# Layer 0 of a two-layer graph network: 104 edge slots a tile in place of 128, and both biases on two reserved slot rows of the scatter

## The chip, the core and the metric

One core of a Trainium2 chip runs the whole program in one launch. The metric is the device time in microseconds (us). The engines are TensorE (PE, with its weight loads as PEld), VectorE (DVE), ScalarE (ACT), GpSimd (POOL) and SyncE (SP), which issues most of the DMAs.

## What is computed

The graph has 50000 nodes with 128 features and 75000 edges: 25000 between random nodes and one self loop for each node, sorted by destination. Two graph layers follow each other, each with a residual and a layer norm. The change is in layer 0:

```python
h = x @ W_neigh.T + b_neigh
h_src = h[src]                       # src, dst of this layer: edge_index[1], edge_index[0]
edge_feats = abs(h[dst] - h_src)
new_h = concat([h_src, edge_feats]) @ W_edge.T + b_edge
seg_sum = segment_sum(new_h, dst, N)
cnt = segment_sum(ones, dst, N)
s = (h + seg_sum) / max(cnt, 1)
z = concat([x, s]) @ W_lin.T + b_lin
x1 = layernorm(x + z)
```

Layer 1 aggregates with degree weights and gates three branches by sigmoids. Its computation is the same before and after.

## The kernel before, in words

**Setup.** The nodes lie in 391 tiles of 128, padded to 392, which are worked in 98 groups of four (TG = 4). Ahead of the layers the kernel sorts the 25000 edges that are no self loops by tile. "Placing" (DVE builds one-hots at L832, PE multiplies at L1407, ACT copies at L1742 and L1748) makes dense columns, and a sort by rank (PE L1470 to L1492, DVE L907 to L929, ACT L1812 and L1813, POOL L641) gives every tile a table of up to 128 slots: the index of the edge's other node (idx0) and its own node within the tile (loc0). A tile with more edges than slots would send the whole program to a general path (`If general > 0`). In this input the fullest tile has 91 such edges. Beside placing, POOL splits the two bias rows into three bf16 pieces each (L620 to L631, a chain in which each step waits for the one before). POOL also computes the inverse square roots of the degrees (L647), the last 92 columns of them after the sort, and only then starts to gather.

**Layer 0**, for group g, on five queues that each run an order written out by hand:

- POOL gathers the rows of x for four tiles, one indirect DMA of 128 rows a tile (L696), three groups ahead, and then raises the variance of group g-1 to the power -1/2 (L704). A tiny instruction (L694) stands ahead of the gathers of the loops.
- SP loads for group g+3 the slots' own nodes, broadcast to all partitions (locb, L466), and the tile's rows of x (xg, L470), stores the results (h1 at L494, h2 at L500, each after a wait for DVE or ACT), waits until PE is done with the scatter, and loads x transposed for group g+2 (L484).
- PE: payloads of g (L1589 and L1592), transposes of the gathered rows of g+1 (L1567), own rows of g+1 spread to the slots (L1576), bias products (L1601) and x products (L1603) of g into banks 6 and 7, edge products of g+1 (L1583), and the scatter of g (L1617), which adds one-hot times payload to the second half of each tile's 256 columns.
- DVE: one-hots of g+1 (L967), residual and statistics of g-1 (L1121, L1125), gather indices of g+3 (L962), scales of g-2 (L1143 to L1146, which wait for POOL's power), differences of g+1 (L1113), the result rows (L1152 to L1155), means (L1134, L1136), the transposed one-hots of g+2 (L974).
- ACT: second half of z times 1/count (L1837), copies out of PSUM (L1830), scaled rows (L1862).

In a product the operand named second in the profile is the one that is loaded as weights, and the first one streams past it. A product of fp32 operands is two passes, each with its own weight load, so eight instructions for four tiles; a transpose is one. The bias products are two bf16 products of 512 columns that open the accumulation in the two banks:

```python
for b in (6, 7):
    mm(bank(b), bias_on[0:96, :], bias_p[0:96]..., start=True, ...)
for t in range(TG):
    mm(psum[:, 3072 + 256 * t:3072 + 256 * (t + 1)], xT[s][:, t, :], wz[:], start=False, ...)
```

Of the kernel before, what the change touches and what calls it, by code (L numbers as in the profile page):

```python
# [14 lines left out]
def build(nc, x_d, xT_d, src_d, srcc_d, dst_d, dstc_d, nextc_d, wn_d, bn_d, we_d, be_d, wl_d, bl_d,  # L15
# [22 lines left out]
    HALF = 2048  # L38
    EPS = 1e-5
    BP = 3  # L40
# [5 lines left out]
    rows_d = nc.dram_tensor("rows_scratch", (1, NPAD), f16).ap()  # L46
# [4 lines left out]
    with ctx:  # L51
# [50 lines left out]
        bias_p = sb("bias_p", [P, 2, 2 * D], bf16)  # L102
        bias_mask = sb("bias_mask", [P, 3])
        bias_on = sb("bias_on", [P, P], bf16)
# [92 lines left out]
        ohT = sb("ohT", [P, TG, P])  # L197
# [5 lines left out]
        locb = sb("locb", [P, 2, TG * P], f16)  # L203
# [22 lines left out]
        gxT = sort_area[:, 0:512].rearrange("p (t n) -> p t n", t=TG)  # L226
        resid = (res, s2T)
        bias_cur = hd[:].rearrange("p t n -> p (t n)").rearrange("p (a n) -> p a n", a=2)
        bias_hi = s1T[:].rearrange("p t n -> p (t n)")[:, 0:2 * D].bitcast(bf16).rearrange("p (a n) -> p a n", a=2)
        bias_t = s2T[:].rearrange("p t n -> p (t n)")[:, 0:2 * D]  # L230
# [29 lines left out]
        bsplit = sem("biases_split")  # L260
# [157 lines left out]
        def _(sp):  # L418
# [25 lines left out]
            for b in range(NB4):  # L444
                n = min(P, NT - b * P)
                sp.dma_start(rows_d[0:1, b * P * P:(b * P + n) * P].rearrange("i (t p) -> t (i p)", p=P),
                             statT[0:n, b, :]).then_inc(rows_st, 16)
# [15 lines left out]
            def l0_load(g, s):  # L463
                if not (isinstance(g, int) and g < 2):
                    sp.wait_ge(ohT_rdy, g - 1)
                sp.dma_start(locb[:, s, :], rows_d[0:1, bass.ds(g * (P * TG), P * TG)].broadcast_to([P, P * TG])).then_inc(rl[s], 16)  # L466
# [18 lines left out]

            def l0_step(g, s):
# [22 lines left out]
            l0_loadT(1, 1)  # L509
            acc_load(acc0_d, D, 0, 0)  # L510
# [50 lines left out]
        def _(pool):  # L561
# [11 lines left out]
            nc.gpsimd.memset(bias_p[:], 0.0)  # L573
# [34 lines left out]
            bs.link(nc.gpsimd.tensor_tensor(bias_mask[:, 0:2], ident[:, 0:2], ident[:, 32:34], ALU.add))  # L608
            bs.link(nc.gpsimd.tensor_tensor(bias_mask[:, 0:2], bias_mask[:, 0:2], ident[:, 64:66], ALU.add))
# [7 lines left out]
            left = bias_f  # L617
            for j in range(BP):
                at = slice(32 * j, 32 * j + 32)
                bs.link(nc.gpsimd.tensor_copy(bias_hi, left[:]))  # L620
                bs.link(nc.gpsimd.tensor_scalar(bias_t[at], bias_hi[at, 1, :], bias_mask[at, 1:2], None, ALU.mult))
                for half in range(2):
                    last = nc.gpsimd.tensor_scalar(bias_p[at, half, :], bias_hi[at, 0, :], bias_mask[at, 0:1], None, ALU.mult)
                bs.link(last)
                for half in range(2):
                    last = nc.gpsimd.tensor_tensor(bias_p[at, half, :], bias_p[at, half, :], bias_t[at], ALU.add)
                bs.link(last)
                if j + 1 < BP:
                    bs.link(nc.gpsimd.tensor_tensor(bias_cur, left[:], bias_hi, ALU.subtract))
                    left = bias_cur  # L630
            nc.gpsimd.tensor_scalar(bias_t[:, 0:1], bias_mask[:, 0:1], 0.0, None, ALU.mult).then_inc(bsplit, 1)  # L631
# [59 lines left out]
            def gathers(g, s, table, width, sems, ready):  # L691
# [1300 lines left out]
```

## Time and profile before

| | |
|---|---|
| median of 3 runs | 1826.36 us (1825.12 to 1827.54) |
| the profiled execution | 1833.45 us |
| its span, first to last instruction | 1831.7 us |
| mean granted PE clock in it | 0.942 |
| layer 0, first to last bias product | 409.7 to 1096.4 us |
| PE busy over the span | 90% |

The times of the runs are those of the program on the device. The span is read from the profile of one further execution. A line of the timeline merges equal neighbours: start, time from the first start to the last end, engine, line, tiles, shapes and how many. PE's ends are modelled and overlap the next start, so the pace is read from start to start. Brackets hold the engine's idle time ahead and what ended it.

### The profile page before, as it was taken

The numbers are of one execution on the slowest core, as the hardware profiler recorded it, in microseconds if no ns is written. First come the engines' busy times: TensorE is split into PE (matmuls) and PEld (weight loads), VectorE is DVE, ScalarE is ACT, GpSimd is POOL, SyncE is SP. The second block draws the span as 40 slices with busy tenths as digits, with TensorE's granted clock in tenths as the row PEclk, the third lists the DMA queues.
The fourth block names the chain that finished last, engine by engine and source line by source line (L and its number), as shares of the span: only waits on it lengthen the run. The fifth ranks groups of instructions, "written<-read, shape, count | busy, mean of one in ns | idle before, by whom it ended". The sixth has DMA issues, their size and how long they took to land.

```text
span 1831.7 us, 49184 instructions
## 1 busy us (share of the span) xinstructions
PE 1656.1 (90%) x11360; PEld 1333.9 (73%) x11360; DVE 1570.9 (86%) x7632; ACT 1226.7 (67%) x3705; POOL 1356.0 (74%) x1545
## 2 busy tenths in 40 slices
PE   2456999949999999999999995999999999999996
PEld 1333555538888888888888885888888888888884
DVE  9997999958777777777777775999999999999997
ACT  2443666615666666666666663888888888888887
POOL 8201999987777777777777755788888888888883
PEclk8556999969999999999999997999999999999998
DMA  1000000016788778878777854445454544444452
GB/s 43 0 0 1 0 0 0 0 46 152 189 186 189 177 191 183 190 181 190 183 192 180 188 150 115 124 122 139 123 137 125 133 127 132 130 129 133 127 133 69
DMA packets 366376, 220.27 MB, mean 120 GB/s; under 512 B 31902, under 2 KB 345801, under 8 KB 366342
## 3 DMA queue, kind: packets, MB, share of 16 engines
q1 hardware_dynamic: 340323, 193.73, 41.9%
q0 software_dynamic: 25088, 25.85, 5.9%
q10 hardware_dynamic: 931, 0.30, 0.1%
q8 instruction: 13, 0.21, 0.1%
q14 instruction: 21, 0.17, 0.0%
HBM read 168.26 MB, written 77.10 MB: 134 GB/s over the span
## 4 chain that ended last, share of the span: by engine, by line
PE 51%; DVE 17%; POOL 11%; issue 10%; ACT 8%; DVEq 1%; ACTq 1%; DMA 0%; POOLq 0%; SPq 0%
PE psum L1603 8%; ACT sort_area L1927 6%; POOL src_oh L641 6%; PE psum L1688 5%; PE psum L1617 4%; PE psum L1583 4%; PE psum L1576 4%; PE psum L1589 4%; PE psum L1592 4%; PE psum L1681 4%; PE psum L1674 4%; POOL dinv L647 3%; DVE nat_area L1253 3%; DVE sort_area L1264 3%; DVE place_oh L832 2%
## 5 line engine op out<-in xcount | busy, mean ns | idle before, releaser
L696 POOL DMA_INDIRECT gx<-h_scratch,gidx x392 | 435.4, 1111 | 119.6 <-issue 104.4
L696 POOL DMA_INDIRECT gx<-in_x,gidx x392 | 420.5, 1073 | 118.1 <-issue 92.1
L1916 ACT ACTIVATE sort_area<-psum,gates 128x128 f32<-128x128 f32 x1176 | 314.8, 400 | 3.2
L1253 DVE SCALAR_TENSOR_TENSOR nat_area<-psum,vec 128x128 f16<-128x128 f32 x1176 | 255.6, 287 | 0.9 <-PE psum L1688 0.7
L641 POOL TENSOR_SCALAR src_oh<-iota,sort_s 128x128 f16<-128x128 f32 x200 | 125.0, 631 | 113.7 <-ACT sort_s L1804 113.7
L1701 PE MATMUL psum<-sort_area,ident 128*128 128x512 f32 x392 | 186.5, 598 | 6.6 <-ACT sort_area L1916 6.6
L1603 PE MATMUL psum<-wz,xT 128*128 128x256 f32 x784 | 185.2, 378 | 0.0
L1603 PEld LDWEIGHTS psum<-wz,xT 128*128 128x128 f32 x784 | 148.3, 189 | 30.2
L1830 ACT ACTIVATE s1T<-psum 128x512 f32<-128x512 f32 x196 | 117.1, 598 | 70.8 <-PE psum L1592 52.7
L1674 PE MATMUL psum<-oh,gx 128*128 128x128 f32 x784 | 152.7, 277 | 3.9 <-DMA gx<-h_scratch,gidx 3.9
L1681 PE MATMUL psum<-own,h1g 128*128 128x128 f32 x784 | 152.7, 277 | 0.0
L1837 ACT ACTIVATE p<-psum,rc 128x128 f32<-128x128 f32 x392 | 112.1, 368 | 41.4 <-PE psum L1617 41.4
L1688 PEld LDWEIGHTS psum<-wk,xT 128*128 128x128 f32 x784 | 103.6, 193 | 45.9 <-issue 45.9
L1617 PEld LDWEIGHTS psum<-s1T,oh 128*128 128x128 f32 x784 | 102.9, 192 | 46.5 <-issue 46.4
L1688 PE MATMUL psum<-wk,sort_area 128*128 128x128 f32 x784 | 113.1, 287 | 18.1 <-DVE sort_area L1264 15.5
L1830 ACT ACTIVATE hd<-psum 128x512 f32<-128x512 f32 x98 | 58.6, 598 | 101.6 <-PE psum L1583 101.6
L1674 PEld LDWEIGHTS psum<-oh,gx 128*128 128x128 f32 x784 | 119.8, 193 | 4.2 <-issue 4.2
L967 DVE TENSOR_TENSOR oh<-iota,loc 128x512 f32<-128x512 f32 x98 | 67.8, 692 | 63.5 <-PE psum L1617 63.4
L1688 PEld LDWEIGHTS psum<-wk,sort_area 128*128 128x128 f32 x784 | 94.9, 191 | 36.0 <-DVE sort_area L1264 36.0
L736 POOL TENSOR_TENSOR rstd_o<-vare,minus_half 128x4 f32<-128x4 f32 x98 | 103.2, 1053 | 23.3 <-DVE vare L1305 21.1
L1681 PEld LDWEIGHTS psum<-own,h1g 128*128 128x128 f32 x784 | 120.0, 193 | 0.1
L704 POOL TENSOR_TENSOR rstd_o<-vare,minus_half 128x4 f32<-128x4 f32 x98 | 102.5, 1046 | 21.1 <-DVE vare L1136 18.8
(370 smaller groups left out, 4576.5 us busy)
## 6 DMA issues: line engine op xcount, KB each, us to landing
h_scratch<-h2g SPq DMA_DIRECT2D x97, 258.0 KB
xg<-in_x SPq DMA_DIRECT2D x97, 256.0 KB
xT<-in_xT SPq DMA_DIRECT2D x97, 256.0 KB
h_scratch<-h1g SPq DMA_DIRECT2D x97, 256.0 KB
h1g<-h_scratch SPq DMA_DIRECT2D x97, 256.0 KB
out<-sort_area SPq DMA_DIRECT2D x97, 256.0 KB, 2.2
h2g<-h_scratch SPq DMA_DIRECT2D x49, 258.0 KB
locb<-rows_scratch SPq DMA_DIRECT2D x98, 128.0 KB
```

What stands on the lines that cost most here:

```text
L641: nc.gpsimd.tensor_scalar(src_oh[:, c, :], iota[:], sort_s[:, s, c, 1:2], None, ALU.is_equal).then_inc(s_src, 1)
L696: nc.gpsimd.indirect_dma_start(out=gx[:, s, t, 0:width], out_offset=None, in_=table, in_offset=bass.IndirectOffsetOnAxis(ap=gidx[:, s, t:t ...
L1253: last = v.scalar_tensor_tensor(dot_junk[:, k, t, :], bank(2 + 3 * s + k)[:, t * P:(t + 1) * P], 0.0, vec[:, k * D:(k + 1) * D], ALU.max, ...
L1603: mm(psum[:, 3072 + 256 * t:3072 + 256 * (t + 1)], xT[s][:, t, :], wz[:], start=False, stop=True, skip_group_check=True)
L1617: last = mm(z2(t), oh[:, s, t, :], pay[:, t, :], start=False, stop=True, skip_group_check=True)
L1674: mm(o, gx[:, s, t, :], oh[:, s, t, :], start=(t == 0), stop=True, skip_group_check=True)
L1681: last = mm(o, h1g[:, s, t, :], own2[:], start=False, stop=True, skip_group_check=True)
L1688: last = mm(bank(2 + 3 * s + k)[:, t * P:(t + 1) * P], src[:, t, :], wk[:, k, :], start=(t == 0), stop=True, skip_group_check=True)
L1701: last = mm(bank(2 + 3 * s), ident[:], ay[:, k].rearrange("p t n -> p (t n)"), start=(k == 0), stop=(k == 1))
L1830: return a.activation(dst, bank(b).rearrange("p (t n) -> p t n", t=TG), func)
L1837: last = a.activation(p2[:, t, :], psum[:, 3072 + 256 * t + D:3072 + 256 * (t + 1)], ACT.Copy, scale=rc[:, bass.ds(TG * g + t, 1)])
L1916: last = a.activation(ay[:, k, t, :], bank(2 + 3 * s + k)[:, t * P:(t + 1) * P], ACT.Relu, scale=gates[:, k, t:t + 1])
```

## The change

Layer 0 works with SL = 104 slots a tile. The stored slot table, its broadcast, the gathers, the transposes, the differences and the edge products have 104 rows or columns a tile; the products take 104 (and 4 x 104 = 416) streamed columns, or weights of 104 columns. The check for too many edges asks for more than 104. The bias products and POOL's splitting go. Slot row 104 of the one-hots is all ones, set once by ACT, and row 105 holds each node's max(count, 1). Their payload rows are the biases, written once by DVE, so that the scatter, which now contracts over 106 rows, adds the constant bias and count times b_lin in the half that is divided by the count. The counts are transposed by PE, copied by ACT, stored to DRAM by SP and loaded for each group into row 105 (l0_loadC), behind the load of x transposed. PE's scatter waits for that load. The first product into each of banks 6 and 7 is now an x product with start=True.

```diff
+    SL = 104
+    SK = SL + 2
     EPS = 1e-5
-    BP = 3
...
-    rows_d = nc.dram_tensor("rows_scratch", (1, NPAD), f16).ap()
+    rows_d = nc.dram_tensor("rows_scratch", (1, NT * SL), f16).ap()
+    cnt_d = nc.dram_tensor("counts_scratch", (1, NPAD), f32).ap()
...
-        gxT = sort_area[:, 0:512].rearrange("p (t n) -> p t n", t=TG)
+        gxT = sort_area[:, 0:TG * SL].rearrange("p (t n) -> p t n", t=TG)
+        cntT = sort_area[:, 512:1024].rearrange("p (b n) -> p b n", b=4)
+        dTs = dT[:].rearrange("p t n -> p (t n)")[:, 0:TG * SL].rearrange("p (t n) -> p t n", t=TG)
+        hds = hd[:].rearrange("p t n -> p (t n)")[:, 0:TG * SL].rearrange("p (t n) -> p t n", t=TG)
         resid = (res, s2T)
-        bias_cur = hd[:].rearrange("p t n -> p (t n)").rearrange("p (a n) -> p a n", a=2)
-        bias_hi = s1T[:].rearrange("p t n -> p (t n)")[:, 0:2 * D].bitcast(bf16).rearrange("p (a n) -> p a n", a=2)
-        bias_t = s2T[:].rearrange("p t n -> p (t n)")[:, 0:2 * D]
...
-                sp.dma_start(rows_d[0:1, b * P * P:(b * P + n) * P].rearrange("i (t p) -> t (i p)", p=P),
-                             statT[0:n, b, :]).then_inc(rows_st, 16)
+                sp.dma_start(rows_d[0:1, b * P * SL:(b * P + n) * SL].rearrange("i (t p) -> t (i p)", p=SL),
+                             statT[0:n, b, 0:SL]).then_inc(rows_st, 16)
...
-                sp.dma_start(locb[:, s, :], rows_d[0:1, bass.ds(g * (P * TG), P * TG)].broadcast_to([P, P * TG])).then_inc(rl[s], 16)
+                sp.dma_start(locb[:, s, :], rows_d[0:1, bass.ds(g * (SL * TG), SL * TG)].broadcast_to([P, SL * TG])).then_inc(rl[s], 16)
...
+            def l0_loadC(g, s):
+                sp.dma_start(oh[SL + 1:SK, s, :, :], cnt_d[0:1, bass.ds(g * (P * TG), P * TG)].rearrange("o (t n) -> o t n", t=TG)).then_inc(cntl[s], 16)
...
                     l0_loadT(g + 2, s)
+                    l0_loadC(g + 2, s)
...
             l0_loadT(1, 1)
+            sp.wait_ge(cnt_sb, 1)
+            for b in range(NB4):
+                n = min(P, NT - b * P)
+                sp.dma_start(cnt_d[0:1, b * P * P:(b * P + n) * P].rearrange("i (t p) -> t (i p)", p=P),
+                             cntT[0:n, b, :]).then_inc(cnt_st, 16)
+            sp.wait_ge(reserved, 1)
+            sp.wait_ge(cnt_st, 16 * NB4)
+            l0_loadC(0, 0)
+            l0_loadC(1, 1)
             acc_load(acc0_d, D, 0, 0)
             l0_load(2, 0)
             acc_load(acc0_d, D, 1, 0)
...
-            left = bias_f
-            for j in range(BP):
-                at = slice(32 * j, 32 * j + 32)
-                bs.link(nc.gpsimd.tensor_copy(bias_hi, left[:]))
-                bs.link(nc.gpsimd.tensor_scalar(bias_t[at], bias_hi[at, 1, :], bias_mask[at, 1:2], None, ALU.mult))
-                for half in range(2):
-                    last = nc.gpsimd.tensor_scalar(bias_p[at, half, :], bias_hi[at, 0, :], bias_mask[at, 0:1], None, ALU.mult)
-                bs.link(last)
-                for half in range(2):
-                    last = nc.gpsimd.tensor_tensor(bias_p[at, half, :], bias_p[at, half, :], bias_t[at], ALU.add)
-                bs.link(last)
-                if j + 1 < BP:
-                    bs.link(nc.gpsimd.tensor_tensor(bias_cur, left[:], bias_hi, ALU.subtract))
-                    left = bias_cur
-            nc.gpsimd.tensor_scalar(bias_t[:, 0:1], bias_mask[:, 0:1], 0.0, None, ALU.mult).then_inc(bsplit, 1)
+            nc.gpsimd.tensor_scalar(bias_at[:, 0, :], bias_f[:, 0, D:2 * D], ident[:, SL:SL + 1], None, ALU.mult)
+            bs.link(nc.gpsimd.tensor_scalar(bias_tmp[:], bias_f[:, 0, 0:D], ident[:, SL + 1:SK], None, ALU.mult))
+            nc.gpsimd.tensor_tensor(bias_at[:, 0, :], bias_at[:, 0, :], bias_tmp[:], ALU.add).then_inc(brow_rdy, 1)
+            nc.gpsimd.tensor_scalar(bias_at[:, 1, :], bias_f[:, 1, 0:D], ident[:, SL + 1:SK], None, ALU.mult).then_inc(brow_rdy, 1)
...
-                    nc.gpsimd.indirect_dma_start(out=gx[:, s, t, 0:width], out_offset=None, in_=table,
-                                                 in_offset=bass.IndirectOffsetOnAxis(ap=gidx[:, s, t:t + 1], axis=0),
+                    nc.gpsimd.indirect_dma_start(out=gx[0:rows, s, t, :], out_offset=None, in_=table,
+                                                 in_offset=bass.IndirectOffsetOnAxis(ap=gidx[0:rows, s, t:t + 1], axis=0),
                                                  bounds_check=last_node, oob_is_err=False).then_inc(sems[s], 16)
...
-                    gathers(g + 3, 1 - s, x_d, D, gat, gidx_rdy)
+                    gathers(g + 3, 1 - s, x_d, SL, gat, gidx_rdy)
...
-            L(v.tensor_scalar(junk[:, 0, 0:ND], rank0[:], float(P) - 0.5, None, ALU.is_gt))
+            L(v.tensor_scalar(junk[:, 0, 0:ND], rank0[:], float(SL) - 0.5, None, ALU.is_gt))
...
-                v.tensor_tensor(oh[:, s], iota[:].unsqueeze(1).broadcast_to([P, TG, P]),
-                                loc0[:, bass.ds(g * TG, TG)].unsqueeze(2).broadcast_to([P, TG, P]), ALU.is_equal).then_inc(oh_rdy, 1)
+                v.tensor_tensor(oh[0:SL, s], iota[0:SL].unsqueeze(1).broadcast_to([SL, TG, P]),
+                                loc0[0:SL, bass.ds(g * TG, TG)].unsqueeze(2).broadcast_to([SL, TG, P]), ALU.is_equal).then_inc(oh_rdy, 1)
...
+            dve.wait_ge(reserved, 1)
             l0_onehots(0, 0)
-            dve.wait_ge(bsplit, 1)
-            v.scalar_tensor_tensor(wz[:, 0:D], wsum[:], okv[:, 0:1], wz[:, 0:D], ALU.mult, ALU.add)
-            L(v.scalar_tensor_tensor(bias_mask[:, 2:3], bias_mask[:, 1:2], okv[:, 0:1], bias_mask[:, 0:1], ALU.mult, ALU.add))
-            v.tensor_scalar(bias_on[:], ones[:], bias_mask[:, 2:3], None, ALU.mult).then_inc(l0w_rdy, 1)
+            dve.wait_ge(brow_rdy, 2)
+            v.scalar_tensor_tensor(pay[96:P], bias_at[96:P, 1, :].unsqueeze(1).broadcast_to([P - 96, TG, D]), okv[96:P, 0:1],
+                                   bias_at[96:P, 0, :].unsqueeze(1).broadcast_to([P - 96, TG, D]), ALU.mult, ALU.add)
+            v.scalar_tensor_tensor(wz[:, 0:D], wsum[:], okv[:, 0:1], wz[:, 0:D], ALU.mult, ALU.add).then_inc(l0w_rdy, 1)
...
-            L(v.tensor_scalar(slot_f[:], n_out[:], okv[:, 0:1], 1.0, ALU.add, ALU.max))
-            L(v.reciprocal(rc[:], slot_f[:]))
+            v.tensor_scalar(cnt[:], n_out[:], okv[:, 0:1], 1.0, ALU.add, ALU.max).then_inc(cnt_rdy, 1)
+            dve.wait_ge(cnt_rdy, 1)
+            L(v.reciprocal(rc[:], cnt[:]))
...
-                v.tensor_tensor(dT[:], gxT, bank(2).rearrange("p (t n) -> p t n", t=TG),
+                v.tensor_tensor(dTs, gxT, bank(2)[:, 0:TG * SL].rearrange("p (t n) -> p t n", t=TG),
...
             pe.wait_ge(l0w_rdy, 1)
             pe.wait_ge(statT_sb, 1)
+            pe.wait_ge(cnt_rdy, 1)
+            pe.wait_ge(both_sb, 2)
+            for b in range(NB4):
+                n = min(P, NT - b * P)
+                last = nc.tensor.transpose(bank(5)[0:n, P * b:P * (b + 1)], cnt[:, b * P:b * P + n], ident[:])
+            last.then_inc(cnt_ps, 1)
...
-                    last = nc.tensor.transpose(bank(1)[:, t * P:(t + 1) * P], gx[:, s, t, :], ident[:])
+                    last = nc.tensor.transpose(bank(1)[:, t * SL:(t + 1) * SL], gx[0:SL, s, t, :], ident[0:SL, 0:SL])
...
-                    last = mm(bank(2)[:, t * P:(t + 1) * P], xg[:, s, t, :], ohT[:, t, :], start=True, stop=True)
+                    last = mm(bank(2)[:, t * SL:(t + 1) * SL], xg[:, s, t, :], ohT[:, t, :], start=True, stop=True)
...
-                mm(bank(3), wnT[:], dT[:].rearrange("p t n -> p (t n)"), start=True, stop=True).then_inc(hd_ps, 1)
+                mm(bank(3)[:, 0:TG * SL], wnT[:], dTs.rearrange("p t n -> p (t n)"), start=True, stop=True).then_inc(hd_ps, 1)
...
-                    mm(bank(4)[:, t * P:(t + 1) * P], dT[:, t, :], wsum[:], start=(t == 0), stop=True, skip_group_check=True)
+                    mm(bank(4)[0:SL, t * P:(t + 1) * P], dTs[:, t, :], wsum[:], start=(t == 0), stop=True, skip_group_check=True)
...
-                    last = mm(bank(4)[:, t * P:(t + 1) * P], hd[:, t, :], wabs[:], start=False, stop=True, skip_group_check=True)
+                    last = mm(bank(4)[0:SL, t * P:(t + 1) * P], hds[:, t, :], wabs[:], start=False, stop=True, skip_group_check=True)
...
-                for b in (6, 7):
-                    mm(bank(b), bias_on[0:96, :], bias_p[0:96].rearrange("p a n -> p (a n)"), start=True, stop=True, skip_group_check=True)
                 for t in range(TG):
-                    mm(psum[:, 3072 + 256 * t:3072 + 256 * (t + 1)], xT[s][:, t, :], wz[:], start=False, stop=True, skip_group_check=True)
-
-            def scatter(g, s):
+                    mm(psum[:, 3072 + 256 * t:3072 + 256 * (t + 1)], xT[s][:, t, :], wz[:], start=(t % 2 == 0), stop=True, skip_group_check=True)
+
+            def scatter(g, s, half):
                 pe.wait_ge(oh_rdy, g + 1)
+                pe.wait_ge(cntl[s], 16 * (g // 2 + 1) if half is None else half * 16)
...
-                    last = mm(z2(t), oh[:, s, t, :], pay[:, t, :], start=False, stop=True, skip_group_check=True)
+                    last = mm(z2(t), oh[0:SK, s, t, :], pay[0:SK, t, :], start=False, stop=True, skip_group_check=True)
...
-                copy4(pay[:], 4).then_inc(pay_sb, 1)
+                a.copy(pay[0:SL], bank(4)[0:SL].rearrange("p (t n) -> p t n", t=TG)).then_inc(pay_sb, 1)
...
-                copy4(gxT, 1).then_inc(gxT_sb, 1)
+                a.copy(gxT, bank(1)[:, 0:TG * SL].rearrange("p (t n) -> p t n", t=TG)).then_inc(gxT_sb, 1)
...
-                copy4(hd[:], 3, ACT.Abs).then_inc(hd_sb, 1)
+                a.activation(hds, bank(3)[:, 0:TG * SL].rearrange("p (t n) -> p t n", t=TG), ACT.Abs).then_inc(hd_sb, 1)
...
+            act.wait_ge(s_done, ND)
+            a.copy(oh[96:P].rearrange("p s t n -> p (s t n)"), ident[96:P, SL:SL + 1].broadcast_to([P - 96, 2 * TG * P])).then_inc(reserved, 1)
+            act.wait_ge(cnt_ps, 1)
+            rest = NT % P
+            countT = bank(5).rearrange("p (b n) -> p b n", b=4)
+            a.copy(cntT[:, 0:NT // P, :], countT[:, 0:NT // P, :])
+            a.copy(cntT[0:rest, NT // P, :], countT[0:rest, NT // P, :]).then_inc(cnt_sb, 1)
```

## Rows read from the trace of the kernel before

**Rows 1.** The page: busy time, share of the span, instructions, by engine
```profile
PE 1656.1 (90%) x11360; PEld 1333.9 (73%) x11360; DVE 1570.9 (86%) x7632; ACT 1226.7 (67%) x3705; POOL 1356.0 (74%) x1545
```
**Rows 2.** A window of layer 0: busy by engine, PEclk, DMA share, GB/s
```profile
700.00:800.00 100.00, 99.41 (x682) 87.16 (x681) 77.17 (x338) 63.03 (x155) 77.28 (x86) 1.00 0.80 186
```
**Rows 3.** Timeline of PE over one group: start, duration, line (in us)
```profile
714.23 0.60 PE L1567 MATMUL psum<-ident,gx 128*128 128x128 f32 x4
714.67 1.06 PE L1576 MATMUL psum<-ohT,xg 128*128 128x128 f32 x8
715.56 0.60 PE L1601 MATMUL psum<-bias_p,bias_on 96*128 96x512 bf16 x2
716.00 1.89 PE L1603 MATMUL psum<-wz,xT 128*128 128x256 f32 x8
717.73 1.02 PE L1583 MATMUL psum<-dT,wnT 128*128 128x512 f32 x2
718.58 1.05 PE L1617 MATMUL psum<-s1T,oh 128*128 128x128 f32 x8
719.47 1.06 PE L1589 MATMUL psum<-wsum,dT 128*128 128x128 f32 x8
...
721.26 0.60 PE L1567 MATMUL psum<-ident,gx 128*128 128x128 f32 x4
```
**Rows 4.** The bias products by line: durations in ns, first and last start
```profile
L1601 PE MATMUL psum<-bias_p,bias_on x196: 376/377/381, 409.7 to 1096.4; 96*128 96x512 bf16 x196
```
**Rows 5.** Timeline of the setup: fp32 weight loads behind a product of 76 columns
```profile
19.92 0.34 PE L1367 MATMUL psum<-td,row 128*128 128x76 f32 x2
19.92 0.19 PEld L1367 LDWEIGHTS psum<-td,row 128*128 128x128 f32 x1 [0.24 <-issue]
20.03 0.30 PEld L1374 LDWEIGHTS psum<-order_sum,ones 128*128 128x128 f32 x2
```
**Rows 6.** Timeline of POOL and DVE in a steady group
```profile
707.34 1.04 POOL L704 TENSOR_TENSOR rstd_o<-vare,minus_half 128x4 f32<-128x4 f32 x1
...
708.64 0.16 DVE L1143 TENSOR_TENSOR rstd_n<-rstd_o,dinv 128x4 f32<-128x4 f32 x1
...
708.82 0.18 POOL L694 TENSOR_TENSOR spare<-ones 1x1 f32<-1x1 f32 x1 [0.43 <-DVE gidx L962]
...
709.02 0.69 DVE L1113 TENSOR_TENSOR dT<-sort_area,psum 128x512 f32<-128x512 f32 x1
```
**Rows 7.** Timeline of POOL: two starts of a group, with no wait between
```profile
794.46 0.18 POOL L694 TENSOR_TENSOR spare<-ones 1x1 f32<-1x1 f32 x1
...
800.96 0.18 POOL L694 TENSOR_TENSOR spare<-ones 1x1 f32<-1x1 f32 x1
```
**Rows 8.** Lines of POOL, window 794.5 to 800.9: the gathers of that group
```profile
L696 POOL DMA_INDIRECT gx<-in_x,gidx x4 | 4.1, 1032 | 1.1 <-issue 1.1
```
**Rows 9.** The page: costliest groups, the gathers of layer 0
```profile
L696 POOL DMA_INDIRECT gx<-in_x,gidx x392 | 420.5, 1073 | 118.1 <-issue 92.1
```
**Rows 10.** Timeline of POOL: the last step of the bias chain
```profile
57.97 0.55 POOL L631 TENSOR_SCALAR s2T<-bias_mask 128x1 f32<-128x1 f32 x1
```
**Rows 11.** DVE's placing one-hots by line, window 39 to 59
```profile
L832 DVE TENSOR_TENSOR place_oh<-iota,sort_area 128x512 f16<-128x512 f32 x27 | 21.2, 859 | 0.0
```
**Rows 12.** The same, window 71 to 85
```profile
L832 DVE TENSOR_TENSOR place_oh<-iota,sort_area 128x512 f16<-128x512 f32 x24 | 14.5, 687 | 0.0
```
**Rows 13.** Timeline of the start of layer 0
```profile
374.96 17.25 POOL L647 TENSOR_TENSOR dinv<-dinv,minus_half 128x12 f32 x2
...
382.51 3.00 SPq L446 DMA_DIRECT2D rows_scratch<-statT  x4
...
389.36 1.05 SPq L466 DMA_DIRECT2D locb<-rows_scratch  x2
...
392.85 0.49 DVE L974 TENSOR_SCALAR ohT<-locb,part 128x512 f32<-128x512 f16 x1 [5.13 <-DMA locb<-rows_scratch]
...
412.76 1.05 PE L1617 MATMUL psum<-s1T,oh 128*128 128x128 f32 x8
```

More of the change, by code:

```diff
@@ L101, in build @@
         bias_f = sb("bias_f", [P, 2, 2 * D])
-        bias_p = sb("bias_p", [P, 2, 2 * D], bf16)
-        bias_mask = sb("bias_mask", [P, 3])
-        bias_on = sb("bias_on", [P, P], bf16)
+        bias_at = sb("bias_at", [P, 2, D])
+        bias_tmp = sb("bias_tmp", [P, D])
+        cnt = sb("cnt", [P, NT])
         vec_row = sb("vec_row", [1, 4 * D + 3])
@@ L196, in build @@
         tile_hi = oh[:].rearrange("p s t n -> p (s t n)")[:, 0:CB * NT // 2].bitcast(f16).rearrange("p (c n) -> p c n", c=CB)
-        ohT = sb("ohT", [P, TG, P])
+        ohT = sb("ohT", [P, TG, SL])
         xT = [sb(f"xT{s}", [P, TG, P])[:] for s in range(2)]
@@ L202, in build @@
         s2T = sb("s2T", [P, TG, P])
-        locb = sb("locb", [P, 2, TG * P], f16)
+        locb = sb("locb", [P, 2, TG * SL], f16)
         p2 = sb("p2", [P, TG, D])
@@ L259, in build @@
         b_chain = sem("bias_steps")
-        bsplit = sem("biases_split")
+        brow_rdy = sem("bias_rows_masked")
+        reserved = sem("reserved_slots_set")
+        cnt_rdy = sem("counts_ready")
+        cnt_ps = sem("counts_transposed")
+        cnt_sb = sem("counts_copied")
+        cnt_st = sem("counts_stored")
+        cntl = [sem(f"l0_counts_loaded{s}") for s in range(2)]
         bcol_w = sem("bias_columns_widened")
@@ L572, in _ @@
             nc.gpsimd.memset(minus_half[:], -0.5)
-            nc.gpsimd.memset(bias_p[:], 0.0)
             nc.gpsimd.memset(bias_f[:], 0.0)
@@ L607, in _ @@
             pool.wait_ge(consts, 3)
-            bs.link(nc.gpsimd.tensor_tensor(bias_mask[:, 0:2], ident[:, 0:2], ident[:, 32:34], ALU.add))
-            bs.link(nc.gpsimd.tensor_tensor(bias_mask[:, 0:2], bias_mask[:, 0:2], ident[:, 64:66], ALU.add))
             pool.wait_ge(wload, 16 * 18)
@@ L689, in _, with gathers @@
                     pool.wait_ge(g_sct, 16 * k + 16)
-            def gathers(g, s, table, width, sems, ready):
+            def gathers(g, s, table, rows, sems, ready):
                 pool.wait_ge(ready, g + 1)
@@ L712, in _ @@
             for g in range(3):
-                gathers(g, g % 2, x_d, D, gat, gidx_rdy)
+                gathers(g, g % 2, x_d, SL, gat, gidx_rdy)
             for g in range(4):
@@ L738, in _ @@
             for g in range(3):
-                gathers(g, g % 2, h1_d, D, gat1, gidx1)
+                gathers(g, g % 2, h1_d, P, gat1, gidx1)
             def l1_step(g, s4):
                 if not (isinstance(g, int) and g + 3 >= NG):
-                    gathers(g + 3, 1 - s4 % 2, h1_d, D, gat1, gidx1)
+                    gathers(g + 3, 1 - s4 % 2, h1_d, P, gat1, gidx1)
                 if not (isinstance(g, int) and g == 0):
@@ L1627, in l0_step @@
                     edge_products(g + 1)
-                scatter(g, s)
+                scatter(g, s, half)
             transposes(0, 0, None)
```

## The prediction

> **What bounds the kernel now.** I read the page first: over the whole span PE is the busiest engine, DVE comes next [rows 1]. That is an average over a setup, layer 0 and layer 1, so I went to the windows. [...] Then PE's timeline over one group. The reader should take start to start: four transposes 0.44 us, own rows 0.89, bias products 0.44, x products 1.73, edge products 0.85, scatter 0.89, the two payload products together 1.79, in all 7.03 us (721.26 less 714.23), with no gap [rows 3]. Over layer 0 the first bias product starts at 409.7 and the last pair at 1096.1 (its second at 1096.4); over 97 intervals that is 7.08, so the steady 7.03 holds nearly everywhere [rows 4]. What PE loses per group is therefore gained 97 times, until another engine is next. So the last views to read are those of the next engine, POOL.
>
> **PE's terms, per group.** The bias products go: 716.00 less 715.56, 0.44 us [rows 3]. The edge products stream 416 columns in place of 512: 0.85 times 96/512 is 0.16. Transposes and own rows stream 104 columns in place of 128, twelve instructions at 0.111 us. If the pace goes by streamed columns, they give 12 x 0.111 x 24/128 = 0.25. But each has its own weight load of 128 columns, and the setup shows what this costs: three fp32 loads of 128 columns stand at 19.92, 20.03 and 20.14 (the second of the pair in 20.03 + 0.30 ends at 20.33 and takes 0.19), 0.11 apart, although the products between them have 76 or 2 columns [rows 5]. A load costs 0.11 us whatever is streamed, so I book nothing here and keep 0.25 as the upper bound. Payloads have weights of 104 columns but still stream 128, the scatter still has weights and streams of 128, and x products stream 256 at 0.216 each: nothing. PE's sum is 0.44 + 0.16 = 0.60 us, a period of 6.43. The bounds are 0.60 and 0.85 (6.18). [...]
>
> **POOL, the next engine.** Its four gathers, the power and the tiny instruction fill 6.50 us when it waits for nobody (794.46 to 800.96) [rows 7]. In the steady group it waits 0.43 us for the indices [rows 6], so it has only that much to give. The trace has no gather of fewer than 128 rows. One takes 1.032 us in that group [rows 8] and 1.073 in the mean of the page [rows 9]. Unchanged, POOL's period is 6.50, or 6.50 + 4 x 0.041 = 6.66 at the mean. Proportional to rows a gather would be 1.032 x 104/128 = 0.84, and the period 6.50 - 4 x 0.19 = 5.7. The first end is the nearer, because it is the only one with a row, so I take a gather at 0.98 to 1.03. POOL then asks for 6.3 to 6.5 and PE for 6.43.
>
> **What is late next.** DVE's scales wait for POOL's power. It ends at 708.38 and the scales start at 708.64 [rows 6]: the slack is 0.26 us. The differences start at 709.02 and end at 709.71, and PE's edge products, which need them, start at 710.70 (717.73 less a period) [rows 3]: 0.99 later. With a period 0.60 shorter and gathers as long as now, the power ends 0.60 later relative to the scales, which uses the 0.26 up and delays the differences by 0.34; and of the 0.99 the bias products' 0.44 go. 0.21 is left for the signal between the engines, so this chain is on the edge. Because both limits sit at 6.4 to 6.5, I take 6.47, a gain of 0.56 a group, 97 times: 54 us. DVE's own work shrinks a little (two operations of 512 columns to 416, 0.1 us) and at 77% of 7.03 it is 5.4 us, below every case.
>
> **Setup.** POOL's bias chain, which ends at 58.5 [rows 10], works beside DVE's placing. With it, 27 placing steps take 20 us (0.74 each) [rows 11]; without it 24 take 14 us (0.58) [rows 12]. The placing chain (DVE, PE, ACT) is the only work of that stretch, so 27 x 0.16 = 4 us are gained, perhaps 5 with the DVE work ahead of it; below, nothing, if the difference is the stage's own start. The four new POOL steps of 128 x 128 end long before. I take 4.
>
> **The added work, at the start of layer 0.** POOL's last powers end at 392.21 (374.96 + 17.25), and the gathers start only then, so everything here has until about 392 to finish for free [rows 13]. ACT's fill of 32 rows x 1024 comes after the flag; ACT has no other work there. DVE's first one-hots wait for it, and behind them stand its scaled weights and the counts; DVE then idles 5.13 us until 392.85, which is their cover. DVE's payload rows (512 columns, 0.7 us as the differences of that size) use the same cover; two small operations go. PE's four transposes of the counts and ACT's copies take the place of nothing and end near 388. SP stores the counts behind the first two loads of xT: four stores took 3.00 us of issue before, and the last of them to the next load about 3.9 (385.5 to 389.36); a locb load then took 3.5 (389.36 to 392.85). So from 391.4: 394.4, 398.3, and the counts are in row 105 at about 402. The first scatter starts at 412.76. SP's queue is blocked meanwhile; behind it stands locb of group 2, used at about 410, which lands near 403. All at nothing, with 8 to 10 us of cover; if that were gone it would cost once, not per group. In the loop SP has one more issue (0.5 us at most, half of the pair in rows 13) behind the load of xT, of 2 KB, and the scatter needs it two periods later, after the x products that already need xT. The DMA engines go from 0.80 to about 0.80 x 7.03/6.47 = 0.87, less the smaller locb. At nothing too, with its rival below.
>
> **Sum.** 54 + 4 = 58 us, less 2 that I set aside for hitches, which slack absorbed until now: 56. The profiled execution takes 1833.45 us (span 1831.7), so its like would be 1777; it lies 7 above the median of the runs, 1826.36, and I forecast 1770 for that.
>
> **Rivals.**
> 1. PE's pace goes by streamed columns and gathers get shorter by a fifth: PE 6.18, POOL 5.7. 97 x 0.85 = 82, and 4: 1740. Rows 5 speak against the first half, nothing for or against the second. 0.13.
> 2. Gathers keep 1.073 and POOL, DVE and PE get in each other's way through the power, the scales and the differences, or DMA at 0.87 delays landings: a period of 6.6 to 6.8. At 6.7, 97 x 0.33 = 32, and 4: 1790, from 1780 on. For it speaks the slack of 0.26 us in rows 6, against it that POOL held 6.50 in rows 7 with everybody waiting for it. 0.16.
> 3. The scatter waits for the counts in each group, being behind 512 KB on SP's queue, and gives back most of the gain: 1800 to 1825. Against it: at 186 GB/s [rows 2] 512 KB are 2.8 us, and two periods are 13. 0.03.
> 4. Slower: a gather of 104 rows takes POOL longer than one of 128. The place is L696; POOL's period is 6.50 plus 4 times what one takes beyond 1.032, so 7.03 is reached at 1.16 us, and the gain of the setup (0.04 a group) is eaten at 1.18. At 1.3 the period is 7.5 and the time 1826 + 97 x 0.5 - 4, 1870. No row speaks for it, only that no such gather is in the trace. 0.04. [...]
> 5. The change doesn't do what it says, and all tiles take the general path: excluded by the input, whose fullest tile has 91 edges. Or an unseen wait leaves the time as it is: 0.02.
>
> **Chances and range.** The forecast, 1762 to 1780, has 0.62. The range takes in rival 2 up to 1788 and of rival 1 the part in which PE gains half of the 0.25: 1746 to 1788. What is left outside is the better half of rival 1, the end of rival 2, and 3 to 5. A measurement of this kernel can tell about 0.2% (4 us) from no change. Faster by more than that 0.94, within 0.02, slower 0.04.
>
> **What would show it.** In the profile after, L1601's products are gone and PE's starts repeat every 6.4 to 6.5 us. Twelve products of 104 columns still stand 0.11 apart (rival 1: 0.09). The edge products take 0.70. The gathers' mean is 0.95 to 1.07; POOL's wait for the indices shrinks to 0.1 or nothing, and DVE shows waits for POOL's power. The placing one-hots from 38 us on run at 0.6 each, and all of layer 0 starts 4 us earlier. No PE wait names a DMA of the counts. The prediction is wrong if the gathers change by more than 0.2 us either way, if PE's starts repeat above 6.6, or if layer 1 (from the last of layer 0 to the end) changes by more than 3 us.

## The result, and the profile after

The changed kernel takes 1818.79 us (median of 6 runs, 1815.98 to 1821.60) against 1826.65 for the kernel before beside it: a ratio of 0.9951 [0.9933, 0.9968], 8 us less. Forecast were 1770, and 1746 to 1788 as the range. The profiled execution takes 1819.48 us (span 1817.7), 14.0 less than the span of before; both profiles are single executions, so the comparison goes by the medians.

The page of the kernel after: the busy times, the chain that ended last, and the two groups of gathers (busy us, mean ns of one, idle before).

```profile
PE 1617.0 (89%) x11168; PEld 1304.3 (72%) x11168; DVE 1552.0 (85%) x7631; ACT 1203.5 (66%) x3708; POOL 1355.0 (75%) x1525
...
POOL 30%; DVE 20%; PE 19%; issue 19%; ACT 8%; DVEq 1%; POOLq 1%; ACTq 1%; DMA 0%; SPq 0%
...
L703 POOL DMA_INDIRECT gx<-in_x,gidx x392 | 447.4, 1141 | 119.4 <-issue 104.3
L703 POOL DMA_INDIRECT gx<-h_scratch,gidx x392 | 435.6, 1111 | 119.0 <-issue 97.3
```

PE lost 39 us of busy time against [rows 1], but POOL now leads the chain. The first gather line answers to [rows 9]: 392 gathers of 104 rows cost 1.141 us each, where those of 128 rows cost 1.073. Fewer rows cost more.

POOL's timeline over one group of the kernel after:

```profile
697.01 0.18 POOL L701 TENSOR_TENSOR spare<-ones 1x1 f32<-1x1 f32 x1
697.40 1.14 POOL L703 DMA_INDIRECT gx<-in_x,gidx  x1 [0.20 <-issue]
698.85 1.19 POOL L703 DMA_INDIRECT gx<-in_x,gidx  x1 [0.30 <-issue]
700.34 1.14 POOL L703 DMA_INDIRECT gx<-in_x,gidx  x1 [0.30 <-DVE vare L1145]
701.79 1.08 POOL L703 DMA_INDIRECT gx<-in_x,gidx  x1 [0.30 <-issue]
702.90 1.04 POOL L711 TENSOR_TENSOR rstd_o<-vare,minus_half 128x4 f32<-128x4 f32 x1
703.94 0.18 POOL L701 TENSOR_TENSOR spare<-ones 1x1 f32<-1x1 f32 x1
```

From 697.01 to 703.94 are 6.93 us, in which POOL never idles for longer than the 0.2 to 0.3 that stand before every gather, also where the profile puts them down to DVE (in [rows 7] this took 6.50). The waits behind it show how that reaches PE (window 390 to 1090 of the kernel after: total us, times, longest):

```profile
DVE rstd_n L1152 <- POOL rstd_o L711: 84.1, 86, 4.0
PEld psum L1598 <- DVE dT L1122: 71.0, 89, 3.8
...
PE psum L1598 <- DVE dT L1122: 35.7, 85, 3.4
```

DVE's scales wait for POOL's power, DVE's differences stand behind the scales, and PE's edge products wait for the differences, in nearly every group. PE's starts repeat every 6.83 and 6.99 us in turn, 6.91 in the mean; over 97 intervals the mean is 7.07, as against 7.11 before. Layer 0 therefore gained 3 us.

What PE asks for where it isn't held up stands in its timeline early in layer 0:

```profile
397.75 0.52 PE L1582 MATMUL psum<-ident,gx 104*128 104x104 f32 x4
398.11 1.06 PE L1591 MATMUL psum<-ohT,xg 128*128 128x104 f32 x8
399.01 1.91 PE L1616 MATMUL psum<-wz,xT 128*128 128x256 f32 x8
400.76 0.86 PE L1598 MATMUL psum<-dT,wnT 128*128 128x416 f32 x2
401.45 1.05 PE L1631 MATMUL psum<-s1T,oh 106*128 106x128 f32 x8
402.35 1.04 PE L1604 MATMUL psum<-wsum,dT 128*104 128x128 f32 x8
403.22 1.04 PE L1607 MATMUL psum<-wabs,hd 128*104 128x128 f32 x8
404.10 0.52 PE L1582 MATMUL psum<-ident,gx 104*128 104x104 f32 x4
404.45 1.06 PE L1591 MATMUL psum<-ohT,xg 128*128 128x104 f32 x8
```

Against [rows 3]: transposes 0.35 or 0.36 (0.44 before), own rows 0.90 (0.89), no bias products, edge products 0.69 (0.85), the two payload products 1.75 (1.79), x products 1.75 (1.73), one group in 6.35. The first scatter starts at 401.45 and no wait of PE names the counts.

The three parts of the 14.0 us between the two profiles: the first edge product starts at 393.20 in place of 402.84 (9.6, of which 10.1 stand already at POOL's first gather, 382.3 for 392.4), layer 0 gives 3.0, and all behind it 1.3. The first part varies from profile to profile: POOL's first gather starts at 389.3 to 392.7 in the four kernels that have the old bias chain, and at 380.1 to 386.6 in the ten without it.

### The profile page after: what moved, and what is told of

It reads as the page before. It is cut to its first block, busy times and chain, and to the rows that moved or that the text cites. A ratio compares the mean times of both kernels' runs of the same rounds, so it can differ in the third digit from the quotient of the medians.

```text
span 1817.7 us, 48976 instructions
## 1 busy us (share of the span) xinstructions
PE 1617.0 (89%) x11168; PEld 1304.3 (72%) x11168; DVE 1552.0 (85%) x7631; ACT 1203.5 (66%) x3708; POOL 1355.0 (75%) x1525
## 3 DMA queue, kind: packets, MB, share of 16 engines
q0 software_dynamic: 25088, 25.85, 6.3%
## 4 chain that ended last, share of the span: by engine, by line
POOL 30%; DVE 20%; PE 19%; issue 19%; ACT 8%; DVEq 1%; POOLq 1%; ACTq 1%; DMA 0%; SPq 0%
POOL gx L703 16%; ACT sort_area L1948 6%; POOL src_oh L648 6%; PE psum L1702 5%; POOL rstd_o L711 4%; PE psum L1695 4%; PE psum L1688 4%; POOL dinv L654 3%; DVE nat_area L1262 3%; DVE sort_area L1273 3%; DVE place_oh L839 2%; DVE h1g L1164 2%; PE psum L1674 2%; DVE stats L1300 1%; PE psum L1416 1%
## 5 line engine op out<-in xcount | busy, mean ns | idle before, releaser
L703 POOL DMA_INDIRECT gx<-in_x,gidx x392 | 447.4, 1141 | 119.4 <-issue 104.3
L703 POOL DMA_INDIRECT gx<-h_scratch,gidx x392 | 435.6, 1111 | 119.0 <-issue 97.3
L1616 PEld LDWEIGHTS psum<-wz,xT 128*128 128x128 f32 x784 | 141.5, 190 | 20.0 <-issue 4.9
L1876 ACT ACTIVATE h2g<-res,shift_q,rstd_q 128x128 f32<-128x128 f32 x196 | 80.7, 482 | 89.0 <-DVE shift_q L1155 89.0
L1876 ACT ACTIVATE h2g<-s2T,shift_q,rstd_q 128x128 f32<-128x128 f32 x196 | 80.7, 483 | 84.1 <-DVE shift_q L1155 84.1
L1631 PEld LDWEIGHTS psum<-s1T,oh 106*128 106x128 f32 x784 | 105.4, 195 | 31.7 <-issue 31.7
L1598 PE MATMUL psum<-dT,wnT 128*128 128x416 f32 x196 | 96.0, 572 | 35.8 <-DVE dT L1122 35.7
```

Source lines behind the costliest of these rows:

```text
L703: nc.gpsimd.indirect_dma_start(out=gx[0:rows, s, t, :], out_offset=None, in_=table, in_offset=bass.IndirectOffsetOnAxis(ap=gidx[0:rows, s, ...
L1876: last = a.activation(h2g[:, s, t, 0:D], resid[s][:, t, :], ACT.Identity, bias=shift_q[:, t:t + 1], scale=rstd_q[:, t:t + 1])
```

## The experiments

Twelve kernels ran. `after` and `before` are the two of the case.

### 1. What makes a gather long: its number of rows

Four kernels change one number of `after`, the rows of layer 0's gathers; the transposes still read 104 rows. `a_g112`, `a_g96` and `a_g120` have their number in the place of 128.

```diff
-                    gathers(g + 3, 1 - s, x_d, SL, gat, gidx_rdy)
+                    gathers(g + 3, 1 - s, x_d, 128, gat, gidx_rdy)
...
-                gathers(g, g % 2, x_d, SL, gat, gidx_rdy)
+                gathers(g, g % 2, x_d, 128, gat, gidx_rdy)
```

`a_g128`: 

> The changed kernel with layer 0's gathers back at 128 rows each (the transposes still read 104 of them); nothing else differs. Theory A (a gather of 104 rows costs POOL about 0.085 us more than one of 128, because of how its rows are spread over the DMA engines, and POOL's four gathers now set layer 0's period): the mean of layer 0's gathers falls from 1.141 to 1.03 or less and the smallest from 1.076 to about 0.99, the period from 6.90 to about 6.50, and the time by 97 x 0.4 = 39 us, to 1780 (1772 to 1788). Rival C (contention in the changed kernel, a DMA share of 0.76 to 0.79 among it, lengthens any gather): the gathers stay at 1.10 to 1.15, more bytes make it no better, and the time stays at 1815 to 1825.

`a_g112`: 

> The changed kernel with layer 0's gathers at 112 rows (16 times 7); nothing else differs. Theory A (what counts is whether the rows divide over all 16 DMA engines): as with 128 rows or a little better, smallest gather 0.95 to 1.0, period 6.35 to 6.50, time 1765 to 1785. Rival B (any gather below the full 128 rows takes a longer way): gathers as with 104 rows, smallest near 1.08, time 1813 to 1823. Rival C (contention): also 1813 to 1823, with gathers that are long only in the steady groups and short at the stage's start.

`a_g96`: 

> The changed kernel with layer 0's gathers at 96 rows (16 times 6), which still holds the fullest tile's 91 edges. Theory A: smallest gather 0.9 to 1.0, period 6.35 to 6.50, time 1765 to 1785; if POOL's cost goes by the rows as well, the gathers are a few hundredths shorter than at 112 rows. Rival B: smallest gather near 1.08 and time 1813 to 1823. Rival C: the fewer bytes make the gathers slightly shorter, 1.08 to 1.12, and the time 1805 to 1818.

`a_g120`: 

> The changed kernel with layer 0's gathers at 120 rows, which 15 divides and 16 doesn't. Theory A: like 104 rows or a little more, smallest gather 1.08 to 1.12, period 6.9 to 7.05, time 1815 to 1830. If the cost goes by the number of rows on each engine, it lies where 128 rows does, 1780. Rival B: as with 104, 1815 to 1825. Rival C: 1815 to 1825, and then 112 rows must be there too.

Two more of the same kind came later, `a_g100` and `a_g103`:

`a_g100`: 

> The changed kernel with layer 0's gathers at 100 rows, which 10 divides and none of 11 to 16; its fullest tile of 91 edges still fits. Theory A1 (a gather whose rows don't divide by 16 costs POOL one fixed price more): smallest gather 1.07 to 1.08, period 6.9, time near 1816. [...] Rival (the cost goes by the number of rows below some bound between 96 and 104): smallest 0.96 to 0.98, time 1760.

`a_g103`: 

> The changed kernel with layer 0's gathers at 103 rows, a prime. So far gathers of 96, 112 and 128 rows showed a smallest duration of 0.960, 0.982 and 0.992, those of 100, 104 and 120 rows 1.067, 1.076 and 1.076; POOL's long pauses came every 31 groups at 96 and 112 rows, every 28 at 104, 120 and 128, every 23 at 100. [...] Theory E (only divisible by 16 or not counts, the pauses have another cause): smallest gather 1.07 to 1.09, period 6.9, pauses every 23 to 28 groups, time 1815 to 1823.

Measured, sorted by rows; the period is that of most groups, read start to start on PE's edge products:

| kernel | rows | smallest gather | period | median us | ratio to before |
|---|---|---|---|---|---|
| a_g96 | 96 | 0.960 | 6.34 | 1759.08 | 0.9618 [0.9600, 0.9636] |
| a_g100 | 100 | 1.067 | 6.9 | 1822.45 (one run) | |
| a_g103 | 103 | 2.279 | 12.0 | 2308.37 | 1.2613 [1.2576, 1.2650] |
| after | 104 | 1.076 | 6.91 | 1818.79 | 0.9951 [0.9933, 0.9968] |
| a_g112 | 112 | 0.982 | 6.40 | 1761.73 | 0.9633 [0.9614, 0.9653] |
| a_g120 | 120 | 1.076 | 6.91 | 1817.48 | 0.9934 [0.9917, 0.9950] |
| a_g128 | 128 | 0.992 | 6.42 | 1775.58 | 0.9706 [0.9689, 0.9723] |

The lines of the gathers by source line, one fence for each kernel (ns smallest, median and largest; first and last start). `a_g128`:

```profile
L703 POOL DMA_INDIRECT gx<-in_x,gidx x392: 992/997/2217, 380.1 to 1022.8; - x196
```

`a_g112`, `a_g96`, `a_g100` and `a_g103`:

```profile
L703 POOL DMA_INDIRECT gx<-in_x,gidx x392: 982/989/1499, 380.4 to 1008.6; - x196
```

```profile
L703 POOL DMA_INDIRECT gx<-in_x,gidx x392: 960/965/1794, 381.9 to 1008.9; - x196
```

```profile
L703 POOL DMA_INDIRECT gx<-in_x,gidx x392: 1067/1135/2213, 385.6 to 1072.1; - x196
```

```profile
L703 POOL DMA_INDIRECT gx<-in_x,gidx x392: 2279/2292/3325, 385.0 to 1556.1; - x196
```

`a_g112` and `a_g96` came out 3 and 6 us under the times expected for them. Contention (rival C) falls: 128 rows are no fewer bytes, and at a DMA share of 0.85 in place of 0.79 (window 600 to 700) they are faster. So does "anything below 128 is slow" (rival B). What theory A says of the row counts holds: 96, 112 and 128 divide by 16 and cost 0.96 to 0.99; 100, 104 and 120 don't and cost 1.07 to 1.08. Its reason, the spread over the DMA engines, was my guess and was not shown: no record here names the engines of a gather. That it isn't load that lengthens them shows at the start of layer 0, where gathers follow each other and PE has nothing to do yet. POOL's timeline there, `after`:

```profile
383.96 1.08 POOL L703 DMA_INDIRECT gx<-in_x,gidx  x1 [0.30 <-issue]
385.35 1.08 POOL L703 DMA_INDIRECT gx<-in_x,gidx  x1 [0.30 <-issue]
```

and `a_g96`:

```profile
383.46 0.97 POOL L703 DMA_INDIRECT gx<-in_x,gidx  x1 [0.30 <-issue]
384.73 0.96 POOL L703 DMA_INDIRECT gx<-in_x,gidx  x1 [0.30 <-issue]
```

103 rows settle that it is more than whether 16 divides them: 2.29 us, 1.2 more than for 100. POOL's queue shows a step as well. Page lines of the queue in `after`, `a_g100` and `a_g103` (packets, MB, share):

```profile
q0 software_dynamic: 25088, 25.85, 6.3%
```

```profile
q0 software_dynamic: 31360, 25.90, 6.3%
```

```profile
q0 software_dynamic: 100352, 28.23, 7.5%
```

25088 packets are 32 for each of the 784 gathers of both layers (in `after`, 12544 lie in layer 0's window, 370 to 1100, and 12544 behind it), the same at 96, 104, 112, 120 and 128 rows; 100352 less layer 1's 392 x 32 leave 87808, 224 for each gather of 103 rows (the same 87808 stand in the window 370 to 1580 of `a_g103`), and 31360 leave 48 at 100 rows. The packets alone don't set the cost: with 32 of them a gather takes 0.960 (96 rows) to 1.076 (104 and 120), with 48 it takes 1.067, with 224 2.279. 100 rows cost no more than 104 or 120, as theory A1 of `a_g100` has it. Theory E of `a_g103` falls, which had 1815 to 1823 us. I had a time above 1870 in mind as well, from pauses or late landings, but what came was POOL's own instruction, 2.29 us, and PE's starts mostly 11.8 to 12.3 apart with no long pauses among them.

### 2. The same gathers in the kernel before

`b_g104` and, with 112, `b_g112`:

```diff
-                    nc.gpsimd.indirect_dma_start(out=gx[:, s, t, 0:width], ...
-                                                 in_offset=bass.IndirectOffsetOnAxis(ap=gidx[:, s, t:t + 1], axis=0),
+                    nc.gpsimd.indirect_dma_start(out=gx[0:width, s, t, :], ...
+                                                 in_offset=bass.IndirectOffsetOnAxis(ap=gidx[0:width, s, t:t + 1], axis=0),
...
-                    gathers(g + 3, 1 - s, x_d, D, gat, gidx_rdy)
+                    gathers(g + 3, 1 - s, x_d, 104, gat, gidx_rdy)
...
-                gathers(g, g % 2, x_d, D, gat, gidx_rdy)
+                gathers(g, g % 2, x_d, 104, gat, gidx_rdy)
```

`b_g104`: 

> The kernel before with its layer 0 gathers at 104 rows in place of 128 (the rows above keep zeros or older rows, which no slot uses), and nothing else. Theory A (104 rows cost POOL about 0.1 us more a gather, in any kernel): smallest gather 1.08, mean about 1.14, POOL asks for 6.9 a group, but PE's 7.03 still sets the period; only the rare pauses of POOL cost more. Time 1826 to 1840. Rival (the long gathers come from the rest of the change, its DMAs or its shorter PE work): smallest gather 0.99, mean 1.07, time within 3 us of before.

`b_g112`: 

> The kernel before with its layer 0 gathers at 112 rows in place of 128, nothing else. Theory: PE's 7.03 sets the period, so shorter gathers bring nothing there; what is left are POOL's rare pauses, 3.6 us of layer 0 in all before, 7.7 us more with 104 rows, and with 112 rows in the changed kernel only 0.7. Time 1824 to 1829, mean of layer 0's period 7.07 to 7.11. Rival (POOL's time is worth something in the steady group too): below 1822.

`b_g104` takes 1838.93 us, 1.0066 [1.0042, 1.0089] of before; its gathers:

```profile
L696 POOL DMA_INDIRECT gx<-in_x,gidx x392: 1076/1097/2270, 389.3 to 1085.6; - x196
```

The floor of 1.076 is there without any other part of the change. The steady period stays at PE's 7.03, and layer 0's loss (mean period 7.185 for 7.106, 7.7 us) lies at three pauses of POOL, one every 28 groups: the intervals from there are 9.42 and 7.13, 9.50 and 8.76, 9.85 and 8.76, where before has 8.63, 7.78 and 7.96, each followed by 7.13. By the ratio 12 us are lost in all; the rest wasn't traced. `b_g112` takes 1826.49, 0.9989 [0.9978, 1.0001], without such pauses. Its gathers take 1.073 in the mean, as those of 128 rows do, so it says nothing of shorter ones in the steady group. `b_g104` shows that longer ones cost nothing there: in the kernel before, POOL's longer gathers cost only through its pauses.

### 3. POOL's bias chain in the setup

`a_chain` puts the old chain back into `after`, and `a_pad` puts 23 linked operations of one column there instead; nothing reads their results.

```diff
             pool.wait_ge(b_rdy, 1)
+            left = bias_f
+            for j in range(3):
+                at = slice(32 * j, 32 * j + 32)
+                bs.link(nc.gpsimd.tensor_copy(bias_hi, left[:]))
...
```

```diff
             pool.wait_ge(b_rdy, 1)
+            for k in range(23):
+                bs.link(nc.gpsimd.tensor_copy(pad[:], ident[:, 0:1]))
```

`a_chain`: 

> The changed kernel with POOL's old bias chain put back into the setup, on tiles of its own that nothing reads afterwards; it does not change the output. Theory: the chain slows DVE's placing beside it (725 against 682 ns an operation) and the work ahead of it, and the sort then starts about 6 to 7 us later, at 172 in place of 165.4; time 1818.8 + 7 to 10. Rival 1 (my own predicted size): 4 us, 1823. Rival 2 (the setup moves with something else, the chain lies beside other work for nothing): sort start within 1 us of 165.4, time 1817 to 1821.

`a_pad`: 

> The changed kernel with 23 linked POOL operations of one column put where POOL's old bias chain stood; they work on a tile of their own. It parts the chain's size from its presence. Theory (the old chain slowed DVE's placing by its large operations): placing stays at 682 ns, and the sort starts within 1.5 us of the changed kernel's 165.4; time 1817 to 1821. Rival (any POOL work there, or the later start of what follows it on POOL, costs): sort start 168 or later, time 1823 or more. Beside this: POOL's long pauses in layer 0 came every 28 groups in the changed kernel, but every 23 with the old chain put back; if the number of POOL's instructions ahead sets the place, they come here at other groups than in the changed kernel, if not, every 28 at the same ones.

The sort starts in these texts are POOL's; read at DVE's first reduction of the sort they are 171.20 before, 164.36 after, 171.56 with the chain and 163.32 with the small operations. `a_chain` takes 1825.78 us, 0.9983 [0.9968, 0.9997]; `a_pad` 1818.79, 0.9947 [0.9933, 0.9961]. DVE's placing in the window 39 to 59 (count, busy, mean ns), `after` and `a_chain`, and then in `a_pad` in the window 35.8 to 40.7, because its small operations end at 40.7:

```profile
L839 DVE TENSOR_TENSOR place_oh<-iota,sort_area 128x512 f16<-128x512 f32 x29 | 17.6, 682 | 0.0
```

```profile
L861 DVE TENSOR_TENSOR place_oh<-iota,sort_area 128x512 f16<-128x512 f32 x27 | 21.3, 862 | 0.0
```

```profile
L842 DVE TENSOR_TENSOR place_oh<-iota,sort_area 128x512 f16<-128x512 f32 x10 | 6.1, 688 | 0.0
```

The chain's wide operations lengthen DVE's beside them by a quarter (862 ns for 682). POOL's small ones don't: they keep it busy for 4.41 of the 4.90 us of that window, and DVE's placing takes 688 ns beside them, for 684 in the same window of `after`, where POOL does nothing. The small ones are over 17 us before the chain would be, but beside them placing keeps its pace, so a busy POOL alone is not the cause. Whether it is the width, the partitions or the types of the chain's operations was not parted. In `a_pad` the four operations of 128 x 128 behind them do lengthen placing, to 940 ns at most; in `after` they end ahead of it, at 33.4. The chain costs 7 us by the medians (6 by the two ratios). In the profiles POOL's first gather starts at 392.7 with it and at 382.3 without. So by the medians the setup accounts for nearly the whole result of 8 us. One premise in the second text was a misreading: the spacing of 23 groups belongs to `a_g100`'s trace. With the chain, as without it, POOL's pauses come every 28 groups, and in `a_pad` too.

### 4. Other numbers of slots

```diff
-    SL = 104
+    SL = 96
```

`a_sl96`, and with 112 `a_sl112`.

`a_sl96`: 

> The changed kernel with 96 slots a tile in place of 104, in its gathers, transposes, own rows, edge products, payloads and masks; the fullest tile's 91 edges still fit. Theory: as with 96-row gathers alone (1759) less what PE saves: edge products 384 columns in place of 416 (0.05 us a group), transposes 0.03 if they go by the streamed columns and own rows nothing, being paced by their weight loads of 128 columns at 0.11: period 6.25, time 1750 (1746 to 1756). Rival 1: all twelve go by columns: 0.05 for the transposes and own rows more, period 6.18, 1744. Rival 2: POOL, which asked for 6.2 to 6.4, bounds it now: no gain, 1757 to 1761.

`a_sl112`: 

> The changed kernel with 112 slots a tile in place of 104 throughout, the biases on rows 112 and 113. Theory A (rows that divide by 16 keep POOL's gathers short, and PE is then the bound): smallest gather 0.98; PE asks for 6.34 plus 0.05 for 448 columns of the edge product and 0.03 for the transposes, so period 6.42 to 6.45; time 1765 (1760 to 1770), though every PE product is wider than with 104. Rival (the slots as such set the time, more slots are never cheaper): 1818 or more.

`a_sl96` takes 1755.17 us, 0.9601 [0.9582, 0.9620], the lowest median here, 4 us under `a_g96`, though the two intervals overlap; its starts repeat every 6.27 and 6.33. `a_sl112` takes 1762.63, 0.9639 [0.9620, 0.9659], every 6.41 and 6.46. From 96 to 104 to 112 slots PE's shortest period goes 6.27, 6.34, 6.41: 0.07 for eight slots a tile, which are 32 columns of the edge product (0.16 x 32/96 = 0.05) and the transposes (0.09 x 8/104 x 4 = 0.03). Nothing is left for the own rows. `a_sl112` holds tiles of up to 112 edges, more than the change, and is 56 us faster than it.

## Why the prediction was wrong

**The step that failed** is the size of one term: "so I take a gather at 0.98 to 1.03". It came to 1.141 in the mean, and POOL asks for 6.91 a group, not 6.3 to 6.5. `a_g128` isolates it: with only the gathers changed, to 128 rows of 1.034 us in the mean, the kernel takes 1775.58 us, 6 from the forecast of 1770, so the term cost 43 us. That 1775.58 lies so near has some luck in it: layer 0 then gives 97 x (7.106 - 6.611) = 48 us, not the 52 that were left of 54 after the hitches, and the setup gives more than its 4. The upper bound of 6.66 was too low as well: it took the mean of the old gathers as the dearest case, though no row held one of fewer rows. What decided was rival 4's mechanism, at its place L703: a 104-row gather takes longer than one of 128. It stopped at 1.141, short of the break-even of 1.16, so the kernel became slightly faster where that rival would have it slower. I had given it 0.04, because "no row speaks for it"; no row spoke against it either, since no gather in the trace of before has fewer than 128 rows.

**PE's terms** were right where they could be read: bias products 0.44, edge products 0.16, own rows 0.111 an instruction with 104 columns as with 128. The transposes do go by columns: four in 0.36 for 0.44, booked at nothing, so what was read from [rows 5], that a load of 128 columns costs 0.11 whatever is streamed, doesn't hold for them. The payloads' gain of 0.04 and the x products' loss of 0.02 weren't booked either. PE asks for 6.34, not 6.43.

**What is late next** was right as a chain (power, scales, differences, edge products), and the waits show it.

**Setup**: the cause was right and the size too small, 4 booked and 7 measured by the medians (10 in the profiles). The two windows of placing gave 0.16 for each of 27 steps, but the first opens at 39 us, when the first and dearest step is over. From the first on, 27 steps took 21.97 us before (36.98 to 58.95) and 16.26 after (35.87 to 52.13), 0.21 each and 5.7 in all, and DVE's work ahead gave 1.1 more.

**Added work**: at nothing, as booked. The counts were in place at 401.45, and the DMA share is 0.79 at the longer period.

**Hitches**: 2 us were set aside. POOL's pauses cost layer 0 3.6 us before and 12.5 after: the four intervals from each pause on sum to 31.12, 32.01 and 32.25, against 4 x 6.905. A steady gain of 0.125 a group, 97 times, is 12; the pauses take 9 back, and 3 remain. One of them in `after`:

```profile
576.45 1.15 POOL L703 DMA_INDIRECT gx<-in_x,gidx  x1 [0.20 <-issue]
581.23 1.09 POOL L703 DMA_INDIRECT gx<-in_x,gidx  x1 [3.62 <-issue]
```

Before, POOL could catch up after a pause; now it sets the period. The same goes for `a_g128` against `a_g112`: both run at 6.4, but the first has pauses of 3.4 to 4.2 us and the second a single one of 1.08, and they are 14 us apart.

**Rivals 1 to 3 and 5.** Rival 1's shorter gathers don't exist in this form: at 96 rows one takes 0.960, 3% less for a quarter fewer rows. Rival 2 looked for a longer period in contention; experiment 1 rules that out, and at 6.91 the period was beyond it. Rivals 3 and 5 didn't occur.

**Open**: what the pauses are. In the changed kernel they come every 28 groups at 104, 120 and 128 rows (3.2 to 4.2 us each), every 31 at 96 rows (1.7 us) and every 23 at 100 (2.1 to 3.2 us). At 112 rows they are short, 1.08 us and less, at group 62 in `a_g112` and at 31 and 93 in `a_sl112`. 103 rows show no regular ones, and none over 1.41 us once the first groups are through. What sets the spacing was not shown, and it wasn't pursued.

## What to carry to other kernels

The price of an indirect DMA on POOL, which issues it, went by whether 16 divides its rows more than by how many there are: 0.960 to 0.992 us at 96, 112 and 128 rows, 1.067 to 1.076 at 100, 104 and 120, and 2.279 at 103. For gathers like these (rows of 512 bytes, one index a partition), try a multiple of 16 for the slots (96 or 112 here) and avoid 103; other row sizes and other odd numbers weren't run. When the engine that bounds a loop is relieved, the next one's every term is on the path (0.107 us more for each gather cost 43 us here), so a term that no row of the trace shows needs both ends open, and its own small run ahead of the design. POOL work that seems to lie beside DVE's is worth moving or dropping if its operations are like the bias chain's, beside which placing took 862 ns in place of 682.

## What was unexpected of the hardware

A gather of 103 rows took POOL 2.29 us, one of 104 1.08 and one of 96 0.96, and its packets rose from 32 to 224. In that kernel the clock granted to PE was lower as well. Window 700 to 800 of `a_g103` (busy us of PE, PEld, DVE, ACT, POOL; granted clock, DMA share, GB/s):

```profile
700.00:800.00 100.00, 74.96 (x398) 65.88 (x397) 61.86 (x198) 35.57 (x92) 89.57 (x50) 0.79 0.50 112
```

PE waits some 3 us of every group of 12 there, and the granted clock is 0.79 in the mean (1.00 from 702 to 708, 0.50 from 720 to 724), where `after` has 1.00 with PE at 96% between 600 and 700.
